# Four graph layers in a software pipeline: five parts become six, with a new order of turns

**Profile.** How to read it: one execution, slowest core, us unless ns; L and a number is a source line. 1 busy time by engine, 2 the same in 40 slices (tenths; PEclk the granted TensorE clock), 3 DMA queues, 4 the chain that set the end, 5 groups by cost and what they waited for, 6 DMA issues and landing times. The chain is left out here.

```text
span 2613.7 us, 34564 instructions
## 1 busy us (share of the span) xinstructions
PE 2289.8 (88%) x10892; PEld 1501.9 (57%) x10892; DVE 1796.1 (69%) x4497; ACT 1536.1 (59%) x3461; POOL 259.6 (10%) x184
## 2 busy tenths in 40 slices
PE   7568989899898989999898989989899998978875
PEld 5244656556475656657565665747566574745634
DVE  3548587776868777686877777686776768676342
ACT  2427476674748566574847657484765748465432
POOL 0000101001010100111010100101010010101000
PEclk7679999999999999999999999999999999989898
DMA  5406153342616244251615334161433416143020
GB/s 160 112 24 146 41 122 72 92 107 57 143 40 142 53 111 100 65 129 33 158 45 120 82 80 114 38 157 49 113 81 81 114 44 150 41 113 81 25 49 16
DMA packets 231764, 228.68 MB, mean 87 GB/s; under 512 B 26272, under 2 KB 226208, under 8 KB 231200
## 3 DMA queue, kind: packets, MB, share of 16 engines
q1 hardware_dynamic: 231584, 226.48, 36.2%
HBM read 16.66 MB, written 8.39 MB: 10 GB/s over the span
## 5 line engine op out<-in xcount | busy, mean ns | idle before, releaser
L560 PE MATMUL b_ring<-ptb,whb 128*128 128x512 f32 x1024 | 476.1, 612 | 70.8 <-issue 51.6
L736 ACT ACTIVATE Zf<-Zf,GQ 128x512 f32<-128x512 f32 x512 | 364.8, 714 | 133.9 <-DVE GQ L923 133.9
L933 DVE STREAM_TRANSPOSE Sf<-Zf 128x512 f32<-128x512 f32 x512 | 336.4, 690 | 90.1 <-DMA ptf<-Sf 83.6
L560 PEld LDWEIGHTS b_ring<-ptb,whb 128*128 128x128 f32 x1024 | 190.7, 195 | 298.5 <-issue 298.5
L923 DVE CUSTOM_DVE_ANT_1 Zf<-s_ring,mask 128x512 f32<-128x512 f32 x512 | 322.6, 681 | 57.5 <-PE s_ring L576 57.4
L496 PE MATMUL b_ring<-W,xtb 128*128 128x258 f32 x1024 | 278.4, 407 | 69.3 <-ACT Zb L717 39.5
L496 PEld LDWEIGHTS b_ring<-W,xtb 128*128 128x128 f32 x1024 | 187.5, 197 | 180.5 <-ACT Zb L717 46.0
L725 ACT ACTIVATE Zb<-Zb,Gb 128x512 f32<-128x512 f32 x320 | 229.4, 722 | 53.1 <-DVE Gb L915 52.7
L702 ACT ACTIVATE whb<-b_ring 128x258 f32<-128x258 f32 x320 | 117.7, 379 | 231.8 <-PE b_ring L506 184.5
L717 ACT ACTIVATE Zb<-b_ring,whb 128x512 f32<-128x512 f32 x320 | 199.7, 688 | 56.2 <-issue 24.1
L506 PE MATMUL b_ring<-W,ht 128*128 128x258 f32 x1024 | 228.1, 380 | 3.8 <-DVE pre L990 3.8
(11 more groups left out here) (125 smaller groups left out, 3689.1 us busy)
## 6 DMA issues: line engine op xcount, KB each, us to landing
ptf<-Sf SPq DMA_DIRECT2D x1024, 128.0 KB, 2.7
ptb<-Sb SPq DMA_DIRECT2D x512, 128.0 KB, 2.7
x_in<-x_dram SPq DMA_DIRECT2D x16, 512.0 KB, 3.5
out_dram<-ob SPq DMA_DIRECT2D x16, 512.0 KB, 2.6
W<-w_dram SPq DMA_DIRECT2D x2, 1024.0 KB, 11.8
Zb<-adj_dram SPq DMA_DIRECT2D x1, 1024.0 KB, 6.3
ht<-w3t_dram SPq DMA_DIRECT2D x1, 1024.0 KB, 7.2
ht<-w4t_dram SPq DMA_DIRECT2D x1, 1024.0 KB, 9.7
```

The costliest lines, as they stand in the source:

```text
L560: last = pe.matmul(job.bank[:, :], whb[:, h % 2, j, k * P:(k + 1) * P], ptb[:, :, :, j, :].rearrange("p a t r -> p t a r"), start=j == 0, ...
L736: act.activation(z, z, ACT.Exp, bias=GQ[:, q % 2, g:g + 1], scale=-1.0, accum_out=zs1[:, t, HG * m + g:HG * m + g + 1]).then_inc(probs["f" ...
L933: dve.transpose(S[part][:, half, :, tile].rearrange("p c j r -> p c (j r)"), by_c(Z[part][:, t])).then_inc(turned(part, n, t)[0], 1)
```

**Starting point.**

| what | value |
|---|---|
| time, median of 3 runs | 2624.84 us (2621.85 to 2625.81) |
| the profiled execution's own time, and its span | 2615.55 us, 2613.7 us |
| TensorE matmul busy | 2289.8 us, 88% |
| TensorE weight load busy | 1501.9 us, 57% |
| VectorE busy | 1796.1 us, 69% |
| ScalarE busy | 1536.1 us, 59% |
| GpSimd busy | 259.6 us, 10% |
| mean granted TensorE clock | 0.956 |

**Reference program.**

```python
# x: [16, 512, 256], adj: [512, 512]
x = layernorm(x + L0(x))    # h = x @ W; softmax(leaky(h.a0 + (h.a1)^T), masked) @ h, joined with h
x = layernorm(x + L1(x))    # 8 heads of 32: softmax(q k^T / sqrt(32), masked) @ v, then @ Wo.T + bo
x = layernorm(x + L2(x))    # one head of 256: softmax(leaky(f1 + f2^T), masked) @ Wh
x = layernorm(x + L3(x))    # 4 heads of 256: elu(softmax(...) @ Wh), joined (1024), an output head
                            # of 256, elu, then w2(relu(w1)), residual, layernorm, gamma, beta
```

**Change tried.** Part f is split: g is layer 1, f is layer 2 alone, and each has an iteration of its own, so that a runs three ahead, g two, f one. There is one iteration more (20, not 19). The strings of turns are new, and there are six sets of them, for the pipeline's beginning, middle and end. Layer 2's rows are now built in Zb, and BACK_ORDER places them between layer 3's heads 1 and 2. The turned rows of b, c and f share two buffers in ptb. Layer 0's rows are turned by VectorE and transfers, no longer by TensorE, and its attention multiplies blocks of 32 columns. Layer 3's broadcast of a column becomes a transpose with a strided output, where it was a matmul with a permuted identity. The value bias bv is multiplied by Wo once and added to bo. The tile pre is gone: ht and ob are written directly and changed in place. The dense layers' tiles xte and hidden lie in layer 2's xtf and whf, with waits for that.

```diff
-def front_stages():
+def round_stages():
     s = [("norm", 0), ("xbo", 1), ("xpose", 1), ("qk", 1), ("v", 1)]
...
-    return s + [("zbc", 1), ("hattn", 1), ("oproj", 1), ("norm", 1),
-                ("xpose", 2), ("wh", 9), ("fbc", 9), ("exp", 9), ("ptrans", 9), ("attn", 9), ("norm", 2)]
+    return s + [("zbc", 1), ("hattn", 1), ("oproj", 1), ("norm", 1)]
...
-STAGES = {"a": [("xpose", 0), ("wh", 0), ("addh", 0), ("fbc", 0), ("exp", 0), ("ptrans", 0), ("attn", 0)],
-          "f": front_stages(),
+STAGES = {"a": [("xpose", 0), ("wh", 0), ("addh", 0), ("fbc", 0), ("exp", 0), ("turn", 0), ("attn", 0)],
+          "g": round_stages(),
+          "f": [("xpose", 2), ("wh", 9), ("fbc", 9), ("exp", 9), ("ptrans", 9), ("attn", 9), ("norm", 2)],
           "b": back_stages(),
...
-AHEAD = {"a": 2, "f": 1, "b": 0, "c": -1, "e": -1}
-ITERATIONS = range(-2, B + 1)
+PE_TURNED = "fc"
+AHEAD = {"a": 3, "g": 2, "f": 1, "b": 0, "c": -1, "e": -1}
+ITERATIONS = range(-3, B + 1)
+BACK_ORDER = (("c", H3), ("b", 0), ("b", 1), ("f", 9), ("b", 2), ("b", 3))
+PHASES = ("begin", "first", "middle", "late", "last", "end")
 TURNS = {
-    "sp": "9f 2b 5f 2b 3f 4b 1e",
...
+    "middle": {
+        "sp": "6g 2b 3g 2b 4g 2b 4g 2b 2a 1e",
+        "pe": "4c 1b 1f 1b 2c 1f 1g 1f 1g 1c 6g 2c 1g 2c 1g 1c 1b 1g 5b 1g 3b 3f 1b 1e 1b 1g 3b 2g 1f 1g 3b 1g 2f "
+              "2b 2f 3b 1g 2b 1a 1e 1b 1a 2b 2f 1b 1a 1b 1a 1g 2e 1g 1e 1a 1g 1e 1g 3b 1a",
...
-        BV, BO, B2, GAMMA, BETA = (sb(n, [P, D]) for n in ("BV", "BO", "B2", "GAMMA", "BETA"))
+        BO, B2, GAMMA, BETA = (sb(n, [P, D]) for n in ("BO", "B2", "GAMMA", "BETA"))
...
+        xte = xtf = sb("xtf", [P, K, N])
         whf = sb("whf", [P, T, D + 2])
+        hidden = whf[:, :, :].rearrange("p t n -> p (t n)")[:, 0:K * N].rearrange("p (k n) -> p k n", k=K)
...
-        ptb = sb("ptb", [P, G4, T, T, Q])
+        ptb = sb("ptb", [P, 2, G4, T, T, Q])
...
-        Z = {p: sb(f"Z{p}", [P, T, N]) for p in "fb"}
-        S = {p: sb(f"S{p}", [P, 2, G4, T // 2, T, Q]) for p in "fb"}
-        for tiles in (Z, S, G, ZS, RZ):
-            tiles["a"], tiles["c"] = tiles["f"], tiles["b"]
+        Z = {p: sb(f"Z{p}", [P, T, N]) for p in "gb"}
+        S = {p: sb(f"S{p}", [P, 2, G4, T // 2, T, Q]) for p in "gb"}
+        for tiles in (Z, S):
+            tiles["a"], tiles["f"], tiles["c"] = tiles["g"], tiles["b"], tiles["b"]
...
                     column = whs[:, t, n + 1:n + 2].broadcast_to([P, P])
-                    if part == "b":
-                        last = pe.matmul(job.bank[:, :].rearrange("p (c j s) -> p j c s", c=G4, j=T)[:, t], column,
-                                         ident_cs[:, :], start=True, stop=True)
+                    if part in PE_TURNED:
+                        last = turn(job, t * P, column)
                     else:
-                        last = turn(job, t * P, column)
+                        last = pe.transpose(job.bank[:, :].rearrange("p (c j s) -> p j s c", c=G4, j=T)[:, t], column,
+                                            ident[:, :])
...
                         for j in range(T):
-                            last = pe.matmul(job.bank[:, t % per * n:(t % per + 1) * n],
-                                             pt(part, h)[:, j, t * P:(t + 1) * P], whs[:, j, 0:n],
-                                             start=j == 0, stop=j == T - 1)
+                            if part in PE_TURNED:
+                                turned_rows = pt(part, b, h).rearrange("p a t j r -> p (a t j r)")
+                                last = pe.matmul(job.bank[:, t % per * n:(t % per + 1) * n],
+                                                 turned_rows[:, j * N + t * P:j * N + (t + 1) * P], whs[:, j, 0:n],
+                                                 start=j == 0, stop=j == T - 1)
+                                continue
+                            for a in range(G4):
+                                last = pe.matmul(job.bank[Q * a:Q * (a + 1), t % per * n:(t % per + 1) * n],
+                                                 pt(part, b, h)[:, a, t, j, :], whs[:, j, 0:n], start=j == 0, stop=j == T - 1)
...
                         if part == "f" and b >= 3:
                             dve.wait_ge(*net_done(b, "w1"))
...
                     elif (part, stage) == ("f", "wh"):
+                        if b >= 3:
+                            dve.wait_ge(*net_done(b, "w2"))
```

More of the change, by code:

```diff
@@ L68, with phase, turns @@
           "e": [("xpose", 4), ("w1", 4), ("w2", 4), ("norm", 3), ("norm", 4), ("store", 4)]}
-AHEAD = {"a": 2, "f": 1, "b": 0, "c": -1, "e": -1}
-ITERATIONS = range(-2, B + 1)
-TURNS = {
[10 rows of a table removed]
-}
-def turns(engine):
-    return [turn[-1] for turn in TURNS[engine].split() for _ in range(int(turn[:-1]))]
+PE_TURNED = "fc"
[3 more added lines that the diff above has]
+PHASES = ("begin", "first", "middle", "late", "last", "end")
+TURNS = {
+    "begin": {
[13 rows of a table added]
+    },
+    "first": {
[13 rows of a table added]
+    },
+    "middle": {
[10 rows of a table added]
+    },
+    "late": {
[11 rows of a table added]
+    },
+    "last": {
[11 rows of a table added]
+    },
+    "end": {
[13 rows of a table added]
+    },
+}
+def phase(t):
+    if t <= 0:
+        return "first" if t == 0 else "begin"
+    return "middle" if t < B - 2 else ("late", "last", "end")[t - B + 2]
+def turns(engine, t):
+    return [turn[-1] for turn in TURNS[phase(t)][engine].split() for _ in range(int(turn[:-1]))]
 def take_turns(engine, steps):
@@ L96, in take_turns @@
         parts = {p: steps(p, t + AHEAD[p], STAGES[p]) for p in STAGES if 0 <= t + AHEAD[p] < B}
-        for p in turns(engine):
+        for p in turns(engine, t):
             next(parts.get(p, iter(())), None)
@@ L144, in place_jobs @@
         parts = {p: fillings(p) for p in STAGES if 0 <= t + AHEAD[p] < B}
-        for p in turns("pe"):
+        for p in turns("pe", t):
             for key in next(parts.get(p, iter(())), ()):
@@ L255, in probs_at @@
         def probs_at(part, h):
-            return ROUNDS * HG if part == "f" else T * head_index(part, h)
-        def recip_index(part, h):
-            return K if part == "f" else head_index(part, h)
+            return T * head_index(part, h)
         def which(part, h):
-            return {"a": 1, "f": 0, "b": h % 2, "c": 2}[part]
+            return h % 2 if part == "b" else 0
         def zbuf(part):
             return Z[part]
-        def pt(part, h):
-            tiles = ptb[:, :, :, :, :] if part == "c" else ptf[:, which(part, h)]
-            return tiles.rearrange("p a t j r -> p (a t j r)").rearrange("p (j n) -> p j n", j=T)
+        front = [key for b in range(B) for key in [("a", b, 0)] + [("g", b, q) for q in range(ROUNDS)]]
@@ new lines, in graph_layers, with before, back_pt @@
+        back = [(p, t + AHEAD[p], h) for t in ITERATIONS for p, h in BACK_ORDER if 0 <= t + AHEAD[p] < B]
+        number_in_s = {key: n for users in (front, back)
+                       for n, key in enumerate(key for key in users if key[0] not in PE_TURNED)}
+        def before(part, b, h):
+            users = front if part in "ag" else back
+            n = users.index((part, b, h))
+            return users[n - 1] if n else None
+        def back_pt(part, b, h):
+            return ptb[:, back.index((part, b, h)) % 2]
@@ new lines, in before_in_ptb, with pt, layer_2_done, net_done @@
+        def before_in_ptb(part, b, h):
+            n = back.index((part, b, h))
+            return back[n - 2] if n >= 2 else None
+        def pt(part, b, h):
+            return ptg[:, 1] if part == "a" else back_pt(part, b, h)
+        def layer_2_done(b, stage):
+            job = jobs["f", b + 2, stage, 9, T - 1 if stage == "wh" else K - 1]
+            return job.full, job.count
+        def net_done(b, stage):
+            job = jobs["e", b - 3, stage, 4, K - 1]
+            return job.full, job.count
@@ L273, in turn_number, with used @@
         def turn_number(part, b, h):
-            return (H3 if part == "b" else ROUNDS) * b + h
+            return number_in_s[part, b, h]
+        def used(part, b, h):
+            job = jobs[part, b, "attn", h, 0 if part == "a" else K - 1]
+            return job.full, job.count
         def before_in_z(part, b, h, t):
[L281 to L295, removed]
-                return None
-            else:
-                before = jobs["c", b - 1, "ptrans", H3, t]
@@ L299, in before_in_z @@
-            return before.full, before.count
+            last = before(part, b, h)
+            if last is None:
+                return None
+            if last[0] in PE_TURNED:
+                job = jobs[last[:2] + ("ptrans", last[2], t)]
+                return job.full, job.count
+            return turned(last[0], turn_number(*last), t)
         def turned(part, n, t):
-            return (s_turned_b if part == "b" else s_turned_f), T * n + t + 1
```

(122 more changed lines are left out.)

169 lines of the change are left out of this document (87 added, 82 removed), and 77 rows, old and new, of the table TURNS.

**Forecast.** The prediction took TensorE to bound the middle of the run. From 2625 us it took 55 for less TensorE work and 50 for regained idle time, and added 10 for the longer fill: 2530 us, within 2465 to 2615.

**After the run.** Faster: a run takes 2.4% less time than it did.

The kernel after takes 2562.32 us, the median of 4 runs (2552.62 to 2565.19), beside 2625.32 us before: a ratio of 0.9761, 95% interval 0.973 to 0.9791, or 63 us less. The profiled execution took 2552.62 us (span 2550.8 us). It was the quickest of its four, and its granted clock in the first 65 us was 0.93, where all the other profiles of this study have 0.77 to 0.81; its lead of 10 us over the median is no part of the change.

A forecast was written before the change was run, and what follows sets the result against it.

The forecast's parts named there:

- TensorE loses 55 us of work, and the time with it: Layers 0 and 3 on TensorE: 37 us off the broadcast, 37 off layer 0's transposes, attention allowed 80 us for 61.2.
- the term for layer 3's broadcast: Layer 3's logit broadcast on TensorE: 74.2 us in 512 records becomes 256 transposes at about 37 us, so 37 go.
- the projection's waits for ScalarE and VectorE: TensorE's idle time in the middle: the next head's projection waits for ScalarE or VectorE; TensorE is busy 458 of 500 us.
- Layer 0's turning leaves TensorE: Layer 0's half of the 512 transposes moves from TensorE to VectorE and the DMA queue, saving another 37 us.
- a dearer attention: Layer 0's attention in four column groups: 2048 records for 512, 64 us if the rate holds, 80 allowed, 61.2 before.
- The new order gives back a third of 170 us of idle time: Middle of the run: layer 2's own iteration and a second buffer of turned rows take back 50 us of TensorE's idle time.
- the longer fill costs 10: Start of the run: the pipeline fills over one more iteration, adding only 10 us as TensorE is half idle there.
- The way to end slower: Layer 0's attention: short grouped matmuls at 120 ns each for 2048, 185 us more, about 2740 us; slower had chance 0.13.

**Why the prediction came near, and which step of it failed.**

The forecast was 2530 us within 2465 to 2615; 2562.32 us was measured. The direction was right, and the gain was 63 us where 95 was forecast.

The main cause of the outcome is two things of about equal size. With TensorE's work for layer 0 and layer 3's broadcast both put back, the six parts and the new strings alone took 0.9901 of the time before, 28 us less. With the broadcast alone put back the kernel took 2562.41 us beside 2593.73 us with both back, so that, in the new order, taking layer 0's turning off TensorE gave 31 us. The broadcast itself gave nothing that the runs can tell from zero. That the total came as near as it did is partly luck: the 37 us put down for the broadcast are missing, layer 0 gave 13 us more than was put down for it, and part of what the order gave came by a way that the prediction did not have.

Two words are used below for stretches of a run: the steady graphs are the eleven between the first and the twelfth store of a graph's result, and the ends are the filling before and the draining behind them.

1. *TensorE loses 55 us of work, and the time with it.* The work was sized well: between the kernel with both savings undone and the kernel after, TensorE's busy time fell by 52.7 us (2276.2 to 2223.5). **The step that failed is the term for layer 3's broadcast.** It was put down as 37 us off the time because it is 37 us off TensorE. The group did shrink, by 33.7 us. But in the kernel before, with only that change made, the time was 1.0011 of before (0.9998 to 1.0024): over ten graphs the broadcast took 19.3 us less, while TensorE idled 14.4 us more ahead of layer 3's attention, whose records took 8.4 us more. What holds the attention there is the transfer of its turned rows: each of its waits ends 0.09 us after the last piece of them has landed. That wait stood in the trace of the kernel before, with 30.3 us in the same ten graphs; the prediction named only the projection's waits for ScalarE and VectorE. The longer records are the granted clock, which stood at the lower of its two levels for 51.2 us of the ten graphs, beside 34.1 before. In the kernel after, putting the broadcast back adds 16.1 us of work to ten graphs, and idle time takes up 8.9 of it.

2. *Layer 0's turning leaves TensorE.* This term held, and was taken too small: 37 us saved less 19 us for a dearer attention, or 18 us; 31 us were measured. The attention got no dearer: 61.1 us in 2048 records, after 61.2 in 512. TensorE's own time there costs about as much as the whole term: sixteen idle transposes for each graph added to the kernel after, with no copy and no new wait, cost 28.7 us. Yet the 31 us are not made of work alone: over ten graphs the kernel with the turning back works 15.9 us more than the same kernel without it and idles 9.8 more, 8.4 of it while layer 0's attention waits for ScalarE's copies of the turned rows. Copies on ScalarE for which nobody waits cost 6.5 us, within the spread. How the 31 us divide between the work and that wait was not tried apart. Why work is paid in full at this place and not at the broadcast's fits with what stands behind it. In the kernel after, TensorE's next wait of over 0.1 us comes 16 us after layer 0's attention (the median) and lasts 0.15 us; behind the broadcast in the kernel before it came after 3 us and lasted 1.3 us on the mean. The idle time ahead of the group itself does not tell the two places apart: 0.0 us and 0.4 us in ten graphs.

3. *The new order gives back a third of 170 us of idle time, and the longer fill costs 10.* That made 40 us net; 28 were measured (21 between the two profiled executions), and idle time made the smaller part of them. With the order alone, TensorE idles 109.6 us in the steady graphs, beside 132.5 before, so 23 us came back and not 50; at the ends it idles 15 us more. The rest is a term that the prediction did not have: with all the old matmuls back, TensorE's busy time fell by 13.6 us (2289.8 to 2276.2), and by 18.3 in the steady graphs. There the granted clock stood at its lower level for 10.2 us, beside 41.0 before. As records take about twice as long at that level (592 and 1193 ns in layer 3's attention), some 15 of the 18.3 us are the clock, by estimate. The waits of layer 3's projection, behind which it fell in the kernel before, are shorter in the kernel after (25.2 to 7.0 us and 15.7 to 3.0 between 500 and 2000 us), but layer 2's projection now waits 21.5 us for VectorE's maxima of layer 1. In the kernel after the ends idle 26.5 us more than before, and over the run idle time has not fallen (323.9 and 327.3 us). The fill would have cost more: with the middle's strings in all twenty iterations the kernel took 2587.44 us, 25 us more, as the first store came at 547 us and not at 520 to 529.

4. *The way to end slower*, short grouped matmuls at full price, did not come about. The Trainium skill (TensorEngine Tiling (Array Packing), Overview and Tiling Modes) lists the array as 128 rows by 32 columns among its forms, with four tiles, and a speedup of up to 4 where the small dimension is 32 or less. The trace agrees: 61.1 us for 2048 records is 29.8 ns each, 61.2 us for 512 is 119.5 ns, a factor of 4.0.

That the time fell by nearly as much as TensorE's busy time (63 and 66.3 us) is therefore no proof that one made the other. The runs divide the 63 us otherwise: the order about 28, layer 0's work about 31, the broadcast's 33.7 us of work about 0; the 4 us left over are within what the kernel before varies between sets of runs (2620.5 to 2625.3 us). A busy time can also shrink with no work gone: with the order alone, the projection of layer 3's heads took 165.2 us over ten graphs where it had taken 174.4, with the same 640 records and the same median of 381 ns. The Trainium skill (Perfetto Trace Analysis, Identifying the Most-Contended Engine) says that the matmul busy share is no good measure of how close a kernel is to its roofline, because pipelined instructions look smaller in the trace. Here too the busy time does not measure the work, though by another way, the granted clock.

What of the new order made its 28 us, the split of layers 1 and 2, the place of layer 2 among layer 3's heads or the second buffer of turned rows, was not tried apart, since the strings fit all of them together. Layer 0's change was not tried in the old order either.

**What to carry to other kernels.**

On the engine that bounds a kernel, a saved microsecond counts only at a place where the engine does not wait soon after: before a saving enters the sum, read how soon the next group that depends on another engine comes and how long TensorE idles ahead of it, and price the two places apart. A shorter wait can pay twice, as the granted clock may stay up behind it: look whether the same records got shorter before a smaller busy time is called less work. A deeper pipeline must be priced in three stretches, filling, steady and draining; here the ends took back in idle time what the steady graphs gained. When two totals agree, undo the parts one at a time before believing that one made the other.

**What the runs showed of the hardware.**

- Four 32-column matmuls side by side kept the full factor of 4 at only 128 moving columns (29.8 ns for each record), as fast for the work as one of 128 columns.
- A float32 transpose of 128 columns took 40.5 us / 256 = 158 ns where the matmul with a permuted identity took 74.2 us / 256 = 290 ns, in two records. Its strided output in PSUM cost nothing that shows: plain transposes of the same size and count took 147 (37.7 us) to 165 ns (42.2 us) in the same run.
- The granted clock in the first 65 us was 0.93 in one profile and 0.77 to 0.81 in the seven others; in the next 65 us all eight fell to between 0.62 and 0.69, with TensorE busy for 32 to 37 of 65 us.
- In the steady graphs the granted clock still stood at its lower level (1.2 GHz) for 41.0 us in the kernel before, where most falls came during or soon behind a wait of 1.9 us or more, and for 3.4 us in the kernel after. The same four matmul records took 1.14 us at the full clock and 2.09 at the lower.
- A wait that the profile puts down to issue can be one for a transfer: all 36 waits ahead of layer 3's attention, in ten graphs of the kernel before, ended 0.09 us after the last piece of a transfer had landed.
